# Attention as one run of 768 steps, with the query projection moved to other steps and one reciprocal for each block

## The diff under test

The blocks become one run of 768 steps: the scores of a new block are issued between the last values of the old one. The query projection of the next pair takes the long block's first 16 steps (first half), its steps 16 to 23 and, two parts at a time, the next short block's first four (second half). The accumulators are copied out in four copies of 64 partitions, ordered so that one reciprocal and one multiplication do for 128 partitions; each accumulator is released by a semaphore of its own. The output projection starts with the first block's tokens, waits for the last division only at its fifth tile, and takes the heads from 8 on first; half of one slab of its weights is loaded during attention.

```diff
-        self.ca = [at(f"ca{i}", [128, 512], F32, RES + 48 * KB + 4 * KB * i) for i in range(2)]
-        self.cb = [at(f"cb{i}", [128, 512], F32, RES + 50 * KB + 4 * KB * i) for i in range(2)]
-        self.rc = at("rc", [128, 512], F32, RES + 56 * KB)
+        self.cc = [at(f"cc{i}", [128, 512], F32, RES + 48 * KB + 4 * KB * i) for i in range(2)]
+        self.cl = [at(f"cl{i}", [128, 512], F32, RES + 50 * KB + 4 * KB * i) for i in range(2)]
...
             e.wait_ge(S["sc"], 48 * 8)
-            load_wo(e, m, S, 2)
+            load_wo(e, m, S, 2, 0, NDC, "wo2")
+
+            load_wo(e, m, S, 3, 8, NDC, "wo4")
...
     e.wait_ge(S["cs"], 2 * NPAIR)
-    load_wo(e, m, S, 3)
+    load_wo(e, m, S, 3, 0, 8, "wo3")
...
+    def values(n):
+        pair, qb, g = STEPS[n]
+        blk, last = 2 * pair + qb, 16 * (qb + 1) - 1
+        lo = max(0, 32 * g - 512 * qb)
+        P = m.pslot[n % NP]
+        if g >= 16 * qb:
+            e.wait_ge(S["mk"], 32 * pair + g + 1)
+        else:
+            e.wait_ge(S["ex"], n + 1)
+        v0 = g * 768 + (pair // 4) * 192
+        if g == 0 and blk >= 1:
+            e.wait_ge(S["cea"], blk)
+        mm(m.ps_ca[:, lo:512], m.v_sb[:, v0:v0 + 128], P[:, lo:512], g == 0, g == last)
+        if g == 0 and blk >= 1:
+            e.wait_ge(S["ceb"], blk)
+        mm(m.ps_cb[:, lo:512], m.v_sb[:, v0 + 64:v0 + 192], P[:, 512 + lo:1024],
+           g == 0, g == last).then_inc(S["av"], 1)
...
+    for n in range(len(STEPS) + LAG):
+        if n < len(STEPS):
+            scores(n)
+        if n >= LAG:
+            values(n - LAG)
+        if n < len(STEPS):
+            pair, qb, g = STEPS[n]
+
+            if qb == 1 and pair + 1 < NPAIR:
+                if g < 16:
+                    q_part(pair + 1, 0, g)
+                elif g < 24:
+                    q_part(pair + 1, 1, g - 16)
+                if g == 18:
+                    q_rotate(pair + 1, 0)
+            if qb == 0 and pair >= 1:
+                if g < 4:
+                    q_part(pair, 1, 8 + 2 * g)
+                    q_part(pair, 1, 9 + 2 * g)
+                if g == 7:
+                    q_rotate(pair, 1)
...
-    e.wait_ge(S["cs"], 2 * NPAIR)
+
+    e.wait_ge(S["ex"], len(STEPS))
     e.wait_ge(S["k2"], 48)
     for i in range(8):
+
+        if i == 0:
+            e.wait_ge(S["cs"], 2 * NPAIR - 1)
+        if i == 4:
+            e.wait_ge(S["cs"], 2 * NPAIR)
...
-        e.tensor_copy(m.ca[qb], m.ps_ca)
-        e.tensor_copy(m.cb[qb], m.ps_cb).then_inc(S["cev"], 1)
+        e.tensor_copy(m.cc[qb][0:64, :], m.ps_ca[0:64, :])
+        e.tensor_copy(m.cl[qb][0:64, :], m.ps_ca[64:128, :]).then_inc(S["cea"], 1)
+        e.tensor_copy(m.cc[qb][64:128, :], m.ps_cb[64:128, :])
+        e.tensor_copy(m.cl[qb][64:128, :], m.ps_cb[0:64, :]).then_inc(S["ceb"], 1)
 
     def divide(blk):
-
         pair, qb = blk // 2, blk % 2
-        e.wait_ge(S["cev"], blk + 1)
-        if blk >= 1:
-            e.wait_ge(S["cs"], blk)
-        e.reciprocal(m.rc[0:64, :], m.ca[qb][64:128, :])
-        settle(e.reciprocal(m.rc[64:128, :], m.cb[qb][0:64, :]))
-        dst = m.ctx_sb[:, pair * NT + qb * 512: pair * NT + (qb + 1) * 512]
-        e.tensor_tensor(dst[0:64, :], m.ca[qb][0:64, :], m.rc[0:64, :], ALU.mult)
-        e.tensor_tensor(dst[64:128, :], m.cb[qb][64:128, :], m.rc[64:128, :], ALU.mult).then_inc(S["cs"], 1)
+        e.wait_ge(S["ceb"], blk + 1)
+        settle(e.reciprocal(m.cl[qb], m.cl[qb]))
+        e.tensor_tensor(m.ctx_sb[:, pair * NT + qb * 512: pair * NT + (qb + 1) * 512], m.cc[qb], m.cl[qb],
+                        ALU.mult).then_inc(S["cs"], 1)
...
+            if blk >= 2:
+
+                e.wait_ge(S["cs"], blk - 2)
+            if blk >= 1:
+                evict(blk - 1)
             if qb == 1:
-                evict(blk - 1)
                 if blk >= 2:
                     divide(blk - 2)
                 divide(blk - 1)
-                if pair + 1 < NPAIR:
-                    q_rope(pair + 1, 0)
-            elif blk >= 1:
-                evict(blk - 1)
             for v in range(16):
                 n = 48 * pair + (0, 32)[qb] + v
                 P = m.pslot[n % NP].rearrange("p (h q) -> p h q", h=2)[:, :, 32 * v:32 * v + 32]
                 e.wait_ge(S["ex"], n + 1)
                 e.tensor_tensor(P, P, mk2, ALU.mult).then_inc(S["mk"], 1)
-                if qb == 1 and v == 6 and pair + 1 < NPAIR:
-                    q_rope(pair + 1, 1)
+                if qb == 1 and v == 3 and pair + 1 < NPAIR:
+                    q_rope(pair + 1, 0)
+                if qb == 0 and v == 8 and pair >= 1:
+                    q_rope(pair, 1)
```

More of the change, by code:

```diff
@@ L25 @@
 NP = 6
+STEPS = [(p, qb, g) for p in range(NPAIR) for qb in range(2) for g in range(16 * (qb + 1))]
 KB = 1024
@@ L143, in __init__ @@
         self.wqslab = [at(f"wqslab{i}", [128, NDC * 128], BF16, R1 + 16 * KB + 4 * KB * i)
[L144 to L147, removed]
-        self.ca = [at(f"ca{i}", [128, 512], F32, RES + 48 * KB + 4 * KB * i) for i in range(2)]
-        self.cb = [at(f"cb{i}", [128, 512], F32, RES + 50 * KB + 4 * KB * i) for i in range(2)]
-        self.rc = at("rc", [128, 512], F32, RES + 56 * KB)
+                       for i in range(3)]
+        self.qa = at("qa", [128, 512], BF16, R1 + 28 * KB)
+        self.t3h = at("t3h", [128, 512], F32, R1 + 29 * KB)
+        self.t4h = at("t4h", [128, 512], F32, R1 + 31 * KB)
+        self.cc = [at(f"cc{i}", [128, 512], F32, RES + 48 * KB + 4 * KB * i) for i in range(2)]
+        self.cl = [at(f"cl{i}", [128, 512], F32, RES + 50 * KB + 4 * KB * i) for i in range(2)]
         self.wo_sb = [at("wo_sb0", [128, NDC * 512], BF16, R2),
@@ L251, in gp_program @@
     for pair in range(NPAIR):
[L252 to L255, removed]
+        if pair >= 3:
+            e.wait_ge(S["qp"], 2 * (pair - 2))
+        e.dma_start(out=m.wqslab[pair % 3].rearrange("p (c m) -> p c m", c=NDC),
+                    in_=m.d_wq[pair]).then_inc(S[f"wq{pair % 3}"], 16)
         if pair == 11:
             e.wait_ge(S["sc"], 48 * 8)
-            load_wo(e, m, S, 2)
+            load_wo(e, m, S, 2, 0, NDC, "wo2")
+            load_wo(e, m, S, 3, 8, NDC, "wo4")
     e.wait_ge(S["qp"], 2 * NPAIR - 1)
-    load_wo(e, m, S, 0)
+    load_wo(e, m, S, 0, 0, NDC, "wo0")
     e.wait_ge(S["qp"], 2 * NPAIR)
-    load_wo(e, m, S, 1)
+    load_wo(e, m, S, 1, 0, NDC, "wo1")
     e.wait_ge(S["cs"], 2 * NPAIR)
-    load_wo(e, m, S, 3)
+    load_wo(e, m, S, 3, 0, 8, "wo3")
     def shared(k):
@@ L319, in gp_program, with load_wo @@
     gather_rows(e, m, S, NC2 - 1)
-def load_wo(e, m, S, dc):
-    e.dma_start(out=m.wo_sb[dc].rearrange("p (c n) -> p c n", c=NDC), in_=m.d_wo[dc]).then_inc(S[f"wo{dc}"], 16)
+def load_wo(e, m, S, dc, c0, c1, done):
+    e.dma_start(out=m.wo_sb[dc].rearrange("p (c n) -> p c n", c=NDC)[:, c0:c1, :],
+                in_=m.d_wo[dc][:, c0:c1, :]).then_inc(S[done], 16)
 def gather_rows(e, m, S, c):
@@ L498, in q_part @@
             if th == 0:
-                e.wait_ge(S[f"wq{pair % 2}"], 16 * (pair // 2 + 1))
+                e.wait_ge(S[f"wq{pair % 3}"], 16 * (pair // 3 + 1))
             if pair >= 1:
                 e.wait_ge(S["q34"], 2 * (pair - 1) + th + 1)
-        i = mm(m.ps_q[th], m.wqslab[pair % 2][:, c * 128:(c + 1) * 128],
+        i = mm(m.ps_q[th], m.wqslab[pair % 3][:, c * 128:(c + 1) * 128],
                m.xown[th][:, c * 512:(c + 1) * 512], c == 0, c == NDC - 1)
@@ L509, in q_rotate, with scores @@
         mm(m.ps_q[th], m.rt_sb, m.qa, True, True).then_inc(S["qr"], 1)
+    def scores(n):
+        pair, qb, g = STEPS[n]
+        lo = max(0, 32 * g - 512 * qb)
+        qs, sc = m.qslot[pair % 2], m.ps_sc[n % 2]
+        keys = (3 - pair // 4) * T + g * 128
+        if g == 0:
+            e.wait_ge(S["q34"], 2 * pair + qb + 1)
+        if n >= 2:
+            e.wait_ge(S["ex"], n - 1)
+        mm(sc[:, lo:512], m.k_sb[0:64, keys:keys + 128],
+           qs[0:64, qb * 512 + lo:(qb + 1) * 512], True, True)
+        mm(sc[:, 512 + lo:1024], m.k_sb[64:128, keys:keys + 128],
+           qs[64:128, qb * 512 + lo:(qb + 1) * 512], True, True).then_inc(S["sc"], 1)
+    def values(n):
+        pair, qb, g = STEPS[n]
+        blk, last = 2 * pair + qb, 16 * (qb + 1) - 1
+        lo = max(0, 32 * g - 512 * qb)
+        P = m.pslot[n % NP]
[11 more added lines that the diff above has]
+           g == 0, g == last).then_inc(S["av"], 1)
     e.wait_ge(S["kd"], 4 * NBLK)
@@ L586, in route_tile @@
         t.then_inc(S["lg"], 1)
-    e.wait_ge(S["cs"], 2 * NPAIR)
+    e.wait_ge(S["ex"], len(STEPS))
     e.wait_ge(S["k2"], 48)
     for i in range(8):
+        if i == 0:
+            e.wait_ge(S["cs"], 2 * NPAIR - 1)
+        if i == 4:
+            e.wait_ge(S["cs"], 2 * NPAIR)
         for dc in range(4):
             if i == 0:
-                e.wait_ge(S[f"wo{dc}"], 16)
+                e.wait_ge(S["wo4" if dc == 3 else f"wo{dc}"], 16)
             else:
                 e.wait_ge(S["xa"], 4 * (i - 1) + dc + 1)
```

(20 more changed lines are left out.)

## The program it belongs to

```python
q = (x @ Wq).reshape(Bx, Tx, N_HEADS, HEAD_DIM).transpose(0, 2, 1, 3)   # x is normalised, (2, 4096, 2048)
k = (x @ Wk).reshape(Bx, Tx, N_KV_HEADS, HEAD_DIM).transpose(0, 2, 1, 3)
v = (x @ Wv).reshape(Bx, Tx, N_KV_HEADS, HEAD_DIM).transpose(0, 2, 1, 3)
q = _apply_rope(q, cos, sin); k = _apply_rope(k, cos, sin)   # 32 query heads, 8 key heads of 64
scores = jnp.einsum('bhtd,bhsd->bhts', q, k)
scores = jnp.where(causal[None, None], -jnp.inf, scores)
attn = jax.nn.softmax(scores / np.sqrt(HEAD_DIM), axis=-1)
ctx = jnp.einsum('bhts,bhsd->bthd', attn, v).reshape(Bx, Tx, D_OUT)
return ctx @ Wo
```

## The kernel as it stood

| | before |
|---|---|
| time, median of 3 runs | 3154.98 us (3151.31 to 3339.86) |
| the profiled execution, time and span | 3150.56 us, 3149.0 us |
| cores, span | 3114.4 to 3149.0 us |
| TensorE busy | 2724.7 us (87%) |
| ScalarE busy, its exponentials (L765) | 972.7 us, of which 616.4 us in 768 |
| ScalarE idle before an exponential | 92.2 us, of it 77.0 behind TensorE's scores |
| one pair, 675.0 to 720.7 us: TensorE, ScalarE, VectorE busy | 41.95, 40.01, 28.46 us of 45.70 |
| 1117 to 1127 us: TensorE busy, granted clock | 0.00 us, 0.62 |
| 1127 to 1160 us: granted clock, DMA share | 0.86, 0.91 |

### Its profile

The page is one execution under the profiler, slowest core; times in us unless marked ns, Lnnn a source line. Parts: engine busy times, 40 slices in busy tenths (PEclk is TensorE's granted clock), DMA queues, the critical chain, the costliest instruction groups (busy, mean ns, idle before and its releaser), DMA issues.

```text
span 3149.0 us, 51178 instructions; the slowest of 8 cores (3114.4 to 3149.0 us)
## 1 busy us (share of the span) xinstructions
PE 2724.7 (87%) x14050; PEld 1218.6 (39%) x14050; DVE 927.2 (29%) x1564; ACT 972.7 (31%) x1385; POOL 223.8 (7%) x340
## 2 busy tenths in 40 slices
PE   2999799999999989599988999999999998777775
PEld 1444323333333234244664444444444444333332
DVE  5666555666566644111111000000000000000000
ACT  2333288888888822011000111111111110000000
POOL 0000000000000000111000000000000000121111
PEclk8999899999999889799989999999999999788887
DMA  9444400000200264845665878888788789999995
GB/s 143 57 64 61 48 14 15 14 14 8 41 14 8 54 168 143 145 101 114 142 167 116 158 132 152 146 142 154 135 153 156 132 152 180 196 200 196 197 200 154
DMA packets 108985, 361.16 MB, mean 115 GB/s; under 512 B 12240, under 2 KB 67152, under 8 KB 78288
## 3 DMA queue, kind: packets, MB, share of 16 engines
q0 software_dynamic: 60544, 284.75, 52.5%
q1 hardware_dynamic: 48208, 73.12, 7.4%
HBM read 581.20 MB, written 45.11 MB: 199 GB/s over the span
## 4 chain that ended last, share of the span: by engine, by line
PE 67%; issue 11%; DMA 11%; ACT 7%; DVE 2%; another core or an unknown queue 1%; POOL 0%; ACTq 0%; DVEq 0%; SPq 0%; POOLq 0%
PE ps_w L430 43%; ACT pslot L765 6%; DMA places<-wdn_l 5%; PE ps_sc L430 5%; PE ps_ca L430 4%; PE ps_v L430 4%; PE ps_q L430 3%; PE ps_cb L430 3%; PE ps_k L430 2%; PE ps_t L686 1%; DMA res_dram<-stg 1%; PE ps_ssq L430 1%; DMA yc_dram<-yst 1%; PE ps_sum L430 1%; DMA stg<-x_dram 1%
## 5 line engine op out<-in xcount | busy, mean ns | idle before, releaser
L430 PE MATMUL ps_w<-places,xsT 128*128 x3840 | 805.5, 270 | 72.6 <-issue 66.4
L765 ACT ACTIVATE pslot<-ps_sc,consts_sb 128x1024 bf16<-128x1024 f32 (+15 forms) x768 | 616.4, 854 | 92.2 <-PE ps_sc L430 77.0
L430 PEld LDWEIGHTS ps_w<-places,xsT 128*128 128x128 bf16 x3840 | 366.9, 96 | 498.7 <-issue 146.0
L430 PE MATMUL ps_w<-places,hT 128*128 x1920 | 411.0, 301 | 117.6 <-issue 61.8
L835 ACT ACTIVATE sl<-ps_w,slot_sb 128x128 f32<-128x128 f32 x240 | 88.2, 367 | 944.7 <-PE ps_w L430 800.5
L1082 DVE SCALAR_TENSOR_TENSOR h<-ps_w,slot_sb,sl 128x128 bf16<-128x128 f32 x240 | 84.1, 351 | 842.5 <-ACT sl L835 842.5
L430 PEld LDWEIGHTS ps_w<-places,hT 128*128 128x128 bf16 x1920 | 187.4, 98 | 341.1 <-issue 169.2
L430 PE MATMUL ps_sc<-qslot,k_sb 64*128 64x512 bf16 (+15 forms) x1536 | 255.9, 327 | 31.4 <-ACT pslot L765 25.8
L430 PE MATMUL ps_ca<-pslot,v_sb 128*128 128x512 bf16 (+15 forms) x768 | 247.8, 326 | 26.7 <-DVE pslot L976 24.2
L430 PE MATMUL ps_cb<-pslot,v_sb 128*128 128x512 bf16 (+15 forms) x768 | 240.5, 317 | 0.0
L430 PE MATMUL ps_w<-xlnT,places 128*128 128x512 bf16 x1024 | 225.6, 381 | 0.0
(11 more groups left out here) (127 smaller groups left out, 1927.7 us busy)
## 6 DMA issues: line engine op xcount, KB each, us to landing
places<-wgu_l POOLq DMA_DIRECT2D x128, 1024.0 KB, 15.3
places<-wdn_l POOLq DMA_DIRECT2D x64, 1024.0 KB, 19.0
places<-sgu_l POOLq DMA_DIRECT2D x16, 1024.0 KB, 11.0
yc_dram<-yst SPq DMA_DIRECT2D x24, 640.0 KB, 35.0
xown<-xbt POOLq DMA_DIRECT2D x5, 2048.0 KB, 19.3
wqslab<-wq_l POOLq DMA_DIRECT2D x16, 512.0 KB, 5.8
wo_sb<-wo_l POOLq DMA_DIRECT2D x4, 2048.0 KB, 15.8
xt<-xtok SPq DMA_DIRECT2D x8, 1024.0 KB, 5.9
```

Source lines behind the costliest of these rows:

```text
L430: return e.matmul(out, lhsT, rhs, start=start, stop=stop, skip_group_check=True)
L765: e.activation(m.pslot[n_ex % NP].rearrange("p (h q) -> p h q", h=2)[:, :, lo:512], m.ps_sc[n_ex % 2].rearrange("p (h q) -> p h q", h=2)[: ...
```

## Expected

ScalarE's exponentials were taken to pace attention. For each pair 5.8 us removed and 4.6 us added, net 1.2 us, made 19 us in all; with about 14 us at the end, 3155 - 19 - 14 = 3122 us, range 3095 to 3150.

## Timing with the edit

New time over old: 1.0256, so slower.

The kernel became slower: 3233 us against 3153 us on the same chip, ratio 1.0256 with a 95% interval of 1.0231 to 1.0281. I had forecast 3122 us.

A forecast was written before the change was run, and what follows sets the result against it.

The forecast's parts named there:

- Only ScalarE's idle time can be won: Attention stage: ScalarE's exponentials set the pace, busy 40 of 45.7 us a pair; only its idle time and the pause behind.
- The wait of 1.2 us at both block starts: First exponential of both blocks of a pair: new scores stand behind the drain; this 1.2 us wait at each is removed.
- The new wait behind the copies: Block starts: single accumulators, four copies of about 2.5 us; ScalarE idles 1.2 us in the long block, 2.1 in the short.
- 3.1 us of exponentials in ScalarE's hand: Block start: three exponentials still to run, 3.1 us, against about 4.3 us until the scores behind the blocked values are there.
- Query parts out of the narrow steps: Short block: about 0.2 us at each of some twelve narrower steps that query projection fills, 2.4 us a pair, is removed.
- a rotation's wait gone: Behind the rotation of the queries: a wait of 1.0 us a pair, which holds up the masks, is removed.
- a new one of 1.3 us: Short block's narrow steps: the second rotation, three operations of 0.69 us, now falls there and adds 1.3 us a pair.
- The end: After attention: no 10.1 us wait for the last division, nor all 2.9 us for weights, lower clock avoided; about 14 us won.
- The halved reciprocals are off the path: VectorE in attention: the halved reciprocals, 3.35 us each, do not lie on the path that sets the time.
- The strongest way to a slower kernel that I named: 32 blocks: blocked values cost 2 us more each than counted, 64 us, giving 3186 us; slower by over 2% given 0.03.

## Looking back

### Why the prediction was wrong

The main cause of the slowdown is that the change takes away the drain and lengthens the copies at once, while the two accumulators exist only once. Without the drain and with four copies the attention stage takes 796.1 us from first to last exponential, against 717.4 us before; with the change's four copies replaced by two of 128 partitions (and the two reciprocals of before with them) it takes 713.0 us, with the drain put back into the kernel after 730.6 us, and with the four copies and the one reciprocal alone in the kernel before 723.1 us. Two copies each made twice, which hold the accumulators as long, bring the loss back (799.6 us).

Point by point:

- "Only ScalarE's idle time can be won": right, and it can be lost just so. Its idle time before exponentials went from 92.2 to 154.4 us.
- The wait of 1.2 us at both block starts goes away: nearly. From the start of a block's last exponential to the start of the next block's first it took 3.15 us before and 1.38 us after, both boundaries of a pair together: 1.8 us won of 2.4.
- The new wait behind the copies, forecast as 1.2 us in the long block and 2.1 us in the short one, 3.3 us a pair: **this is the step that failed.** The mechanism was right and named, its size was not. I had set 3.1 us of exponentials in ScalarE's hand against 4.3 us until the next scores (3.1 + 2.1 = 5.2 us in the short block). The 3.1 us are what was wrong. The copies can't begin before the old block's last values are done, and without the drain these stand between the new block's scores: the first copy starts 1.9 us (short block) and 2.5 us (long block) behind the new block's first exponential, where it started 0.5 us ahead of it before. So only 1.9 and 2.1 us of exponentials are left when the copies begin. The other side of the comparison was about right: from the first copy to ScalarE's next exponential it took 4.8 and 4.4 us with the clock held up by extra work in TensorE's pauses (all means of the eight cores and of pairs 2 to 15). In that run the fourth to fifth exponential of the short block took 3.83 us against 1.10 before, and the fourth to ninth of the long one 7.67 against 5.11: 5.3 us a pair instead of 3.3. In the kernel after, with the clock falling, the two stretches are 4.05 and 9.12 us: 7.0 us a pair. The copies were mis-sized too, by less: full copies follow one another every 0.60 us (714.16 to 714.76 us in the kernel with two), which gives my 2.5 us for four, but these follow every 0.70 to 0.72 us, so that the first mask comes 2.85 us behind the first copy.
- The clock was no term of my sum inside attention, and I gave no reason for leaving it out. TensorE's pauses of 2.81 and 1.17 us were followed by about 13 us at 0.50 in the pair shown, and in the stage as a whole the half clock cost 34 us: with unread multiplications put into the longer pauses, the stage took 762.1 us instead of 796.1.
- Query parts out of the narrow steps, a rotation's wait gone, and a new one of 1.3 us, together 2.1 us won a pair: mis-sized. With the clock held up, everything outside the boundaries and the two stretches behind the copies was only 0.5 us a pair shorter than before. The rotation's new wait came about as forecast (1.20 us). But the waits at the short block's narrow steps had been 1.9 us and not 2.4 (sum of the mean idle times before its fifth to sixteenth exponential in the kernel before; 0.2 us were left with the clock held up). And eight parts went to the long block's diagonal steps, whose 16 exponentials took as long as before (11.91 and 11.86 us from first to last), though the old wait of 1.0 us was gone from them: from the twentieth to the twenty-fifth exponential, where parts now ran beside them, it took 1.0 us longer. In the change as made the placement was no loss all the same: with it alone put back, attention took 14 us more. With the drain standing it would have been one: 730.6 us with the new placement against 723.1 us with the old one.
- The end, forecast as 14 us won: 8.0 us as the mean of the eight cores (147.1 and 139.1 us from the last exponential to the experts). The 10.1 us wait for the last division fell to 0.65 us, but that for the weights rose from 2.9 to 4.1 us, and the clock that I took to be held up was no higher over the 48 us behind (0.89, and 0.90 before).
- "The halved reciprocals are off the path": right. VectorE lost 88 us of work, and in the kernel before the form with four copies and one reciprocal gained nothing (723.1 against 717.4 us in attention).

The sum: I had 19 us won in attention and 79 us were lost. Of the 98 us between, the waits behind the copies are about 32 (2.0 us by 16 pairs), the gains that came smaller about 35 (2.2 by 16), and the half clock 34; these add to 101, since the means of pairs 2 to 15 stand for all sixteen. The strongest way to a slower kernel that I named was this one, 2 us more at each block start, and 64 us for it. It came close: the waits were 1.9 us a block over my count, the half clock in them included. I gave it 3 chances in 100, with no row to say that 3.1 us of exponentials in hand would do.

The span of the slowest core grew by 81.3 us: 73.5 in attention on the cores shown, 2.3 before it, 8.5 less at its end, and 14.1 in the expert stages. The last part isn't of the change, as far as the traces tell: on core 0 the expert stages were 14 us shorter after than before (1856.5 and 1870.7 us), and the means of the eight cores lie 5 us apart (1880.8 and 1875.7 us).

### What to carry to other kernels

A drain between blocks can be the only slack of a single-buffered accumulator: before taking it away, count the time from the last write to the release of the buffer against the work that the engine which sets the pace still has in hand at that last write (not at the start of the block), and shorten the release first. Work saved on an engine that is off the path (here one reciprocal instead of two) is not worth a longer release of a buffer that TensorE waits for. Count a pause of TensorE twice where its clock falls behind it: with its wait, and with what follows at half speed (here about 49 and 34 us).

### What the runs showed of the hardware

- Copies of 64 partitions that alternate between the lower and the upper half follow one another every 0.70 to 0.72 us at 0.68 to 0.69 us each, one beginning only where the other has ended (695.88, 696.58, 697.30 and 698.01 us); copies of 128 partitions of the same length follow every 0.60 us, overlapping. The Trainium skill, VectorE: DVE Perf Modes, section "Two Vector instructions with no wait between them", gives as a model that an instruction whose input or output starts in another group of 32 partitions than the one before it in that memory starts only once every earlier one has finished. By that rule each of the copies behind the first is held, and the trace agrees.
- The clock fell to 0.50 behind a pause of 2.81 us and one of 1.17 us some 8 us later, in the pair shown; the same pause of 1.17 us left it at 1.00 when the longer one had been filled up to 0.39 us. The Trainium skill, TensorE: Matmul & The Clock Gate, section "What's actually happening", says that the clock is gated by how busy the engine has been recently, with activity releasing the throttle; by that rule unread multiplications are as good as useful ones, and the trace agrees (a granted clock of 0.96 instead of 0.90 over the stage).
- A higher clock isn't a gain by itself: in the run whose ten extra multiplications in the short block stood behind the wait, and so made it longer, the clock was 0.93 and the stage took 810.7 us, against 796.1 us at 0.90.
